# A residual kept in the output rows, and a final add made by an accumulating DMA

### What does this kernel compute?

```python
x = x + layernorm(linear_attention(layernorm(x), W_qkv) @ W_out.T * HD ** -0.5)     # called x2 in the kernel
x = x + layernorm(moe(layernorm(x)))   # 8 experts, top 2, plus a shared expert
```

### What does the change do?

The attention residual x2 is stored to the rows of out in place of x2_rows. The loads of x2 are gone, and so are the additions of the final stage. ScalarE makes three of a group's four normalised tiles and VectorE the fourth, both in the buffer of the sums; GpSimd then issues one DMA of 1 MB per group that adds the buffer to the rows of out. The end waits for these DMAs. GpSimd waits at the start of the final stage for the stores of x2, not for the loads.

```diff
@@ sync_program
-                        sp.dma_start(group_of(x2_g, b, i), x_in[b]).then_inc(s_x2s[b], 16)
+                        sp.dma_start(group_of(out_g, b, i), x_in[b]).then_inc(s_x2s[b], 16)
@@ sync_experts
-            def x2_load(h, m, u):
-                b, t = u // GT, u % GT
-                sp.dma_start(row_tile(x2r[h], m * 2 + b, t), tile_of(x2_g, b, m + h * (STEPS // 2), t)).then_inc(s_fin_x2, 16)
-            with sp.Fori(SPLIT_ROUNDS - 1, SPLIT_ROUNDS) as m:
-                for u in range(ROUND):
-                    tokens(m, u, u + 1)
-                    x2_load(1, m - (SPLIT_ROUNDS - 1), u)
-            sp.wait_ge(s_elo, EXPERTS * NP)
             whole = (SLOT_TILES - AHEAD) // ROUND
-            with sp.Fori(SPLIT_ROUNDS, whole) as m:
-                for u in range(ROUND):
-                    tokens(m, u, u + 1)
-                    x2_load(0, m - SPLIT_ROUNDS, u)
+            with sp.Fori(SPLIT_ROUNDS - 1, whole) as m:
+                tokens(m, 0, ROUND)
...
                 sp.dma_start(rows_of(acc, n), group_of(ffn_g, n % 2, n // 2)).then_inc(s_fin_acc[n % 2], 16)
-                for u in range(2 * n, min(2 * n + 2, ROUND)):
-                    sp.wait_ge(s_ey, 2 * TOK_TILES + n)
-                    x2_load(1, 1, u)
@@ sync_final
-            for n in range(GROUPS):
-                rows = rows_of(x2_of(n), x2_at(n))
-                for done, adds, a, z in ((s_fin_p, POOL_ADDS, 0, POOL_ADDS), (s_fin, GT - POOL_ADDS, POOL_ADDS, GT)):
-                    sp.wait_ge(done, n * adds + adds)
-                    alone(sp, "sp")
-                    sp.dma_start(group_of(out_g, n % 2, n // 2)[:, a:z], rows[:, a:z]).then_inc(s_fo, 16)
-            sp.wait_ge(s_fo, 32 * GROUPS)
+            for b in range(2):
+                sp.wait_ge(s_fo[b], 16 * STEPS)
             sp.wait_ge(s_scd, SLOT_TILES * 16)
@@ pool_final
-            def residual(n):
-                for t in range(POOL_ADDS):
-                    pool.wait_ge(s_fz, n * GT + t + 1)
-                    rows = row_tile(x2_of(n), x2_at(n), t)
-                    nc.gpsimd.tensor_tensor(rows, row_tile(acc, n, t), rows, ALU.add).then_inc(s_fin_p, 1)
-            pool.wait_ge(s_fin_x2, TOK_TILES * 16)
+            def add_to_out(n):
+                pool.wait_ge(s_fz, n * ACT_ROWS + ACT_ROWS)
+                pool.wait_ge(s_fzv, n * (GT - ACT_ROWS) + GT - ACT_ROWS)
+                alone(pool, "pool")
+                pool.dma_start(group_of(out_g, n % 2, n // 2), rows_of(acc, n), accum_op=ALU.add).then_inc(s_fo[n % 2], 16)
+            for b in range(2):
+                pool.wait_ge(s_x2s[b], STEPS * 32)
             make_rstd(0)
             make_rstd(1)
             for n in range(GROUPS):
-                residual(n)
+                add_to_out(n)
                 if n + 2 < GROUPS:
                     make_rstd(n + 2)
@@ act_final
-                for t in range(GT):
+                for t in range(ACT_ROWS):      # ACT_ROWS = 3
@@ vector_final
-            def residual(n):
-                for t in range(POOL_ADDS, GT):
-                    dve.wait_ge(s_fz, n * GT + t + 1)
-                    rows = row_tile(x2_of(n), x2_at(n), t)
-                    nc.vector.tensor_tensor(rows, row_tile(acc, n, t), rows, ALU.add).then_inc(s_fin, 1)
-            dve.wait_ge(s_fin_x2, TOK_TILES * 16)
+            def z_rows(n):
+                r = n % KINDS
+                for t in range(ACT_ROWS, GT):
+                    rows = row_tile(acc, n, t)
+                    nc.vector.tensor_scalar(rows, rows, mv[:, r, t, 0:1], rstd[:, r, t:t + 1], ALU.subtract, ALU.mult)\
+                        .then_inc(s_fzv, 1)
             measure(0)
             measure(1)
             for n in range(GROUPS):
                 shifts(n)
+                z_rows(n)
                 if n + 2 < GROUPS:
                     measure(n + 2)
-                residual(n)
```

More of the change, by code:

```diff
@@ L121, in scratch @@
         return nc.dram_tensor(name, shape, dt).ap()
-    x2_rows = scratch("x2_rows", [TOKENS, D])
     xn2_rows = scratch("xn2_rows", [TOKENS + PADS, 2 * D], F16)
@@ L136, in tile_of @@
         return view[b, bass.ds(i, 1), :, t, :].rearrange("o p d -> (o p) d")
-    x_g, x2_g, xn2_g, ffn_g, out_g = (by_group(r) for r in (x, x2_rows, xn2_rows, ffn_rows, out))
+    x_g, xn2_g, ffn_g, out_g = (by_group(r) for r in (x, xn2_rows, ffn_rows, out))
     with ExitStack() as ctx:
@@ L240, in build_program @@
         start("final", 0)
-        FIRST_HALF = GROUPS // 2
-        x2r = [wk[:, 0:FIRST_HALF * GT * D], part(ew, "final", (GROUPS - FIRST_HALF) * GT * D)]
         start("final", 2 * EXP)
         acc = part(ew, "final", GROUPS * GT * D)
-        assert FIRST_HALF * GT * D <= 2 * EXP and BATCH * GT * D <= EXP and at["final"] <= SH_END
+        assert at["final"] <= SH_END
         ident = sums[0][:, 0, 0:P]
@@ L1163, in build_program @@
         s_scd, s_yfree = sem("scatter_done"), sem("y_free")
[L1164 to L1167, removed]
+        s_fin_acc = [sem(f"final_sums_in{b}") for b in range(2)]
+        s_fst, s_fag, s_fve, s_frs, s_fnm, s_fz, s_fzv = (sem(k) for k in (
+            "final_stats", "final_aggr", "final_var_eps", "final_rstd", "final_shift", "final_z_act", "final_z_dve"))
+        s_fo = [sem(f"final_added{b}") for b in range(2)]
         LAST = SLOT_TILES - 1
@@ L1240, in sync_experts @@
                 sp.dma_start(rows_of(acc, n), group_of(ffn_g, n % 2, n // 2)).then_inc(s_fin_acc[n % 2], 16)
-                for u in range(2 * n, min(2 * n + 2, ROUND)):
-                    sp.wait_ge(s_ey, 2 * TOK_TILES + n)
-                    x2_load(1, 1, u)
         def sync_final(sp):
-            for n in range(GROUPS):
-                rows = rows_of(x2_of(n), x2_at(n))
-                for done, adds, a, z in ((s_fin_p, POOL_ADDS, 0, POOL_ADDS), (s_fin, GT - POOL_ADDS, POOL_ADDS, GT)):
-                    sp.wait_ge(done, n * adds + adds)
-                    alone(sp, "sp")
-                    sp.dma_start(group_of(out_g, n % 2, n // 2)[:, a:z], rows[:, a:z]).then_inc(s_fo, 16)
-            sp.wait_ge(s_fo, 32 * GROUPS)
-            sp.wait_ge(s_scd, SLOT_TILES * 16)
[L1255 to L1263, removed]
+            for b in range(2):
+                sp.wait_ge(s_fo[b], 16 * STEPS)
+            sp.wait_ge(s_scd, SLOT_TILES * 16)
+        ACT_ROWS = 3
         def rows_of(buffer, n):
@@ L1420, in measure @@
                 if n >= KINDS:
-                    dve.wait_ge(s_fz, (n - KINDS) * GT + GT)
+                    dve.wait_ge(s_fz, (n - KINDS) * ACT_ROWS + ACT_ROWS)
                 for t in range(GT):
```

### Where does the old version spend its time?

The page is one execution under the profiler, slowest core; times in us unless marked ns, Lnnn a source line. Parts: engine busy times, 40 slices in busy tenths (PEclk is TensorE's granted clock), DMA queues, the critical chain, the costliest instruction groups (busy, mean ns, idle before and its releaser), DMA issues.

```text
span 1741.5 us, 31758 instructions
## 1 busy us (share of the span) xinstructions
PE 1537.5 (88%) x11161; PEld 999.6 (57%) x11162; DVE 1065.3 (61%) x1910; ACT 673.5 (39%) x1072; POOL 577.3 (33%) x530
## 2 busy tenths in 40 slices
PE   3523999999999999999999999989999999999940
PEld 1212667667566666666766765766666666666620
DVE  6768776775586586477586576655355554443437
ACT  3124533443443443353444343324344444333305
POOL 2232224234133232332431421420334344444317
PEclk9766999999999999999999999999999999999975
DMA  8001102202101301210300221142355646555575
GB/s 362 1 0 72 34 30 56 65 18 68 56 24 39 87 21 42 79 29 18 102 24 24 70 59 46 62 144 97 70 129 128 134 80 156 125 131 115 111 251 193
DMA packets 71295, 145.88 MB, mean 84 GB/s; under 512 B 17936, under 2 KB 17936, under 8 KB 69648
## 3 DMA queue, kind: packets, MB, share of 16 engines
q1 hardware_dynamic: 52416, 103.13, 18.1%
q0 software_dynamic: 18768, 41.24, 11.9%
HBM read 91.32 MB, written 53.02 MB: 83 GB/s over the span
## 4 chain that ended last, share of the span: by engine, by line
PE 60%; DVE 16%; DMA 14%; issue 7%; ACT 2%; POOL 1%; POOLq 0%; DVEq 0%; ACTq 0%; SPq 0%
PE bank L1042 16%; PE bank L1043 16%; PE bank L1044 16%; DMA ffn_rows<-work,tok 13%; PE bank L1452 3%; PE bank L1454 3%; PE bank L1453 3%; DVE work L859 2%; DVE work L842 2%; PE bank L1051 2%; DVE work L747 1%; DVE expert_w L765 1%; PE bank L1462 1%; DVE bn_st L1423 1%; DVE expert_w L734 1%
## 5 line engine op out<-in xcount | busy, mean ns | idle before, releaser
L1042 PE MATMUL bank<-work,expert_w 128*128 128x256 f16 (+1 forms) x1792 | 533.4, 298 | 35.2 <-ACT expert_w L653 19.3
L1043 PE MATMUL bank<-work,expert_w 128*128 128x256 f16 (+1 forms) x1792 | 533.6, 298 | 0.0
L1044 PE MATMUL bank<-work,expert_w 128*128 128x256 f16 (+1 forms) x1792 | 533.0, 297 | 0.0
L1452 PE MATMUL bank<-expert_w,work 128*128 (+1 forms) x781 | 259.7, 333 | 6.6 <-DVE work L1393 5.4
L1454 PE MATMUL bank<-expert_w,work 128*128 (+1 forms) x781 | 259.6, 332 | 0.0
L1453 PE MATMUL bank<-expert_w,work 128*128 (+1 forms) x781 | 259.5, 332 | 0.0
L1042 PEld LDWEIGHTS bank<-work,expert_w 128*128 128x128 f16 x1792 | 176.2, 98 | 115.6 <-issue 20.2
L1043 PEld LDWEIGHTS bank<-work,expert_w 128*128 128x128 f16 x1792 | 176.0, 98 | 77.6 <-issue 4.3
L1044 PEld LDWEIGHTS bank<-work,expert_w 128*128 128x128 f16 x1792 | 176.2, 98 | 63.8 <-issue 4.4
L1283 POOL DMA_INDIRECT ffn_rows<-work,tok x71 | 120.8, 1701 | 263.3 <-issue 125.5
L693 ACT ACTIVATE expert_w<-bank,w_inv 128x256 f32<-128x256 f32 x176 | 82.3, 468 | 192.4 <-PE bank L1044 192.2
(11 more groups left out here) (194 smaller groups left out, 2410.7 us busy)
## 6 DMA issues: line engine op xcount, KB each, us to landing
expert_w<-w_gate_up_in SPq DMA_DIRECT2D x32, 352.0 KB, 3.1
work<-w_gate_up_in SPq DMA_DIRECT2D x8, 1408.0 KB, 6.7
work<-x_in SPq DMA_DIRECT2D x8, 1024.0 KB, 7.7
x_rows<-work SPq DMA_DIRECT2D x8, 1024.0 KB, 4.4
xn_rows<-work SPq DMA_DIRECT2D x8, 1024.0 KB, 4.4
ffn_rows<-expert_w SPq DMA_DIRECT2D x32, 256.0 KB, 2.1
expert_w<-ffn_rows SPq DMA_DIRECT2D x8, 1024.0 KB, 7.1
expert_w<-w_down_main_in SPq DMA_DIRECT2D x16, 256.0 KB, 2.5
```

Of the source, the lines that this page charges most:

```text
L1042: nc.tensor.matmul(bank, left[0], right[0], start=first, stop=False)
L1043: nc.tensor.matmul(bank, left[0], right[1], start=False, stop=False)
L1044: return nc.tensor.matmul(bank, left[1], right[0], start=False, stop=last)
L1452: nc.tensor.matmul(bank, left[0], right[0], start=first, stop=False)
```

### How long did it take before?

| quantity | value |
|---|---|
| median of 3 runs | 1742.36 us |
| the profiled execution's own time | 1743.32 us |
| its span in the trace | 1741.5 us |
| TensorE busy | 1537.5 us (88%) |
| VectorE, ScalarE, GpSimd busy | 1065.3, 673.5, 577.3 us |
| DMA, queue q1 (issued by SyncE) | 103.13 MB, 18.1% of 16 engines' span |
| DMA, queue q0 (issued by GpSimd) | 41.24 MB, 11.9% of 16 engines' span |

### What did the forecast say?

The prediction took the final stage from engine-bound to DMA-bound: first DMA at 1701 us, eight groups of 6.2 us and 2 us to land give 1752, against a span of 1741.5. It forecast 1753 us, 8 times in 10 between 1736 and 1776.

### Faster or slower?

Run time stayed within half a per cent, up by 0.31%.

| quantity | before | after |
|---|---|---|
| median | 1742.36 us (15 runs) | 1746.88 us (15 runs) |
| ratio, 95% interval | | 1.0031 [1.0021, 1.0041] |
| profiled execution: own time, span | 1743.32, 1741.5 us | 1750.63, 1748.9 us |
| GpSimd's first operation of the final stage | 1699.32 us | 1696.71 us |
| from it to the end of the span | 42.2 us | 52.2 us |

The kernel is a little slower: 0.31%, about 5.4 us by the ratio. The profiled execution of after is one of its longer ones, so its stages are compared, not its span. The final stage starts 2.6 us earlier and is 10 us longer.

The account below looks back on a forecast made before the run.

Parts of the forecast that it names:

- the case in which the engines stay the limit: Final stage: large accumulating DMAs near 300 GB/s, engines' 4 us a group the limit, end near 1735 us.
- The 3 us of gain: Before the final stage: without the last x2 loads beside the last scatters, the stage starts 3 us earlier.
- a start-up that stays: GpSimd's gap of 7.51 us before its first operation of the final stage, taken as unchanged by the edit.
- about 4 us a group: Final stage: with additions removed and one normalised tile added, VectorE takes some 4 us a group instead of 4.65.
- the DMA becomes the limit of the final stage: Accumulating DMAs at 6.2 us a group were to exceed the engines' 4 us.
- The step that was mis-sized: Rate of the final accumulating DMAs: 170 GB/s, 6.2 us a group; bounds 120 and 200 GB/s give 1773 and 1745.
- the guess that scatters were slower than the mix: Expert stage: scatters and gathers together 182 GB/s; scatters alone about 120 if gathers run like plain transfers.
- the prediction's sum: Final stage: first operation 1696.3, first DMA 1701, eight groups of 6.2 us, 2 us to land: 1752 us.
- The named way to not slower: Final stage: accumulating DMAs near 300 GB/s, end near 1735 us; chances faster 0.17, within 0.2% 0.11.

Follow-up runs that it names:

- the four variants: Changed kernel with plain final DMAs: 1728.08 us; with groups 4 to 7 plain: 1737.56; with x2 loads back: 1749.95; kernel before without x2 loads: 1737.55.

### Why the kernel became 5 us slower, and where the prediction stood

The main cause is the rate of the accumulating DMA. It adds 8.39 MB into HBM at 205 GB/s, while the same DMAs without the addition run at up to 421 GB/s. With the addition left out of the eight final DMAs, and nothing else changed, the kernel took 1728.08 us instead of 1746.88. The measured steps from the kernel before to the changed one are:

| step | effect |
|---|---|
| loads of the residual and the waits for them left out, nothing else | -3.8 us |
| then also no additions, three normalised tiles on ScalarE and one on VectorE, plain stores by GpSimd | -8.2 us (ratio 0.9978 to 0.9931) |
| then the stores made accumulating | +17.4 us (0.9931 to 1.0031) |
| sum | +5.4 us |

The differences of the first three rows have 95% margins of about 3 to 5 us each, the sum one of 1.7 us. With plain stores the changed kernel saves 12 us, more than the 6.5 us that the prediction gave the case in which the engines stay the limit (1735 us against a span of 1741.5). The addition did not vanish, it moved from two engines that took 4.65 us a group to DMA engines that take 5.1 us a group, and the other engines, now at 3.45 us, wait at the end for their queue to drain. The pace alone makes 3.7 of the 10 us that the final stage grew: 8.39 MB at 205 GB/s take 40.9 us, eight groups at 4.65 us took 37.2. The rest of the stage was 11.3 us against 5.0: the queue can begin only when the first group is through the engines (4.45 us), it lost about 3.2 us until it ran at its full rate, and about 3.6 us at its end.

The prediction, point by point:

- It took the final stage of before for engine-bound, at 4.65 us a group with the plain stores well below. Right: the DMA share there was 0.60.
- It put the first operation of the final stage at 1696.3 us and the first accumulating DMA at 1701. Measured 1696.71 and 1701.16. That these agree to 0.4 us is partly luck, since the start of the final stage varied by 5.3 us between profiles whose code up to there is the same. The 3 us of gain were of the right size by the times (3.8 us with the loads alone left out of the kernel before, 3.3 us lost with them put back into the changed one, each with a margin of 3 us or so; 0.6 to 2.3 us by the profiles), and the reason was half right. It said that the residual's last loads slowed the scatters beside them, one of which took 8.30 us instead of 4.82. Without these loads three of the last four scatters still took 9.23, 7.85 and 7.41 us, beside the 8 MB of sums that are loaded in that stretch. What the loads did cost was the scatters' place: with them each scatter still waited for the landing of the one before at 1638 us, some 3 us later than in the changed kernel, where they had caught up with TensorE's 6.31 us a tile.
- It took the 7.5 us of idle GpSimd in front of the final stage for a start-up that stays. Right: 7.4 us in the changed kernel, 7.8 to 8.1 in the four variants, and in the kernel before with the loads left out the DMA engines had been idle for over 4 us when it ended. The source view of before has what stands there, an instruction at the head of that code:

```profile
L1320 POOLq MODIFY_POOL_CONFIG  x2: 607/607/607, 1691.3 to 1691.3; - x2
```

The Trainium skill, in "GPSIMD Engine Reference", section 2.1 "Instruction dispatch", says that the first call to code freshly loaded by such an instruction pays an untraced load of approximately 6 us. By that rule the gap stays whatever the DMA queues do. The traces agree in kind, with 7.4 to 8.1 us from the end of the last scatter; which part of it is the load no run here took apart.

- It gave the engines about 4 us a group. Measured about 3.45. This hardly mattered, since the DMA was slower.
- It said that the DMA becomes the limit of the final stage. Right, and shown by taking the addition away.
- The step that was mis-sized is the rate: it took 170 GB/s, 6.2 us a group, and bounds of 120 and 200, from a stretch of the expert stage where scatters and gathers ran at 182 GB/s together per unit of share. Measured 205 GB/s, 5.1 us, just outside those bounds. The 182 held for the scatters too. The first line below is the kernel before from 1688 to 1700 us, where GpSimd's queue had only accumulating scatters and SyncE's loads ran beside them, the second the changed kernel from 1725 to 1740 us (packets, MB, share):

```profile
q0 software_dynamic: 198, 0.34, 15.8%
```

```profile
q0 software_dynamic: 1560, 3.10, 112.8%
```

Divided by share and time they give 179 and 183 GB/s. So an accumulating packet cost the same in a short scatter as in a long DMA, and the guess that scatters were slower than the mix was wrong. What the reading could not show is that the queue, kept full, would overlap its packets, to a share of about 1.12 here.

- Against that error stand two others. In the profiled execution the stage took 52.2 us, the prediction's sum gave it 55.7. The rate takes 8.7 us off (40.9 instead of 49.6 us for eight groups); the 3.2 us of start-up, which the sum did not have, and an end of about 3.6 us instead of 2 put half of it back. The forecast of 1753 us was 6 us above the 1746.88 measured, with the direction right and the time inside the range of 1736 to 1776. Some 3 of these 6 us are the end, at 1748.9 us of the span and not at 1752; the rest is in the main that the profiled execution was itself 3.8 us above the median.
- The named way to not slower, that large accumulating DMAs run near 300 GB/s, did not happen. They ran at 205.

The Trainium skill, in "DMA: Bandwidth & Descriptors", section "Rules for kernel authors", has a cast or an accumulation during a DMA issued from GpSimd. The trace agrees: all 8.39 MB are on GpSimd's queue. The same page of the Trainium skill, section "Measured (HBM→SBUF, 128 partitions, SWDGE, issued from GpSimd)", gives 425 GB/s for 16 MB; the plain stores of the kernel with half its groups accumulated reached 421 GB/s in the other direction.

### What carries over to other kernels?

An accumulating DMA is no free addition: in this kernel it moved 2 KB rows into HBM at half the rate of a plain store. At the very end, where the queue must run empty, that cost 17.4 us. From this one would look for a place where the DMA queue has slack for twice its bytes and other work hides the drain; no run here tried one. Before moving work onto the DMA engines compare us per group on both sides, 4.65 against 5.1 here, add the start and the drain of the queue, and read the DMA share of that stage, not that of the whole span. A rate worked out from a short stretch by its share is the rate at a share of 1; here the full queue ran at 1.12. Where the chain of waits ends before the span does, look at what the DMA queues still hold.

### What did the runs show of the hardware that was not expected?

- The rate of an accumulating DMA is steady and close to half of the plain one: 205 to 206 GB/s against 418 to 423, in one queue, at DMA shares of 1.12 and 1.03.
- The same 1 MB went out in packets of about 2 KB with the addition and about 4 KB without it (4353 packets for 8.62 MB, 2176 for 8.39 MB), and a packet took nearly as long in both, 0.179 and 0.163 us. A plain 2 KB packet of SyncE's stores took 0.082 us. Whether the addition or the smaller packets on GpSimd's queue make the difference no run took apart.
- GpSimd's issue of a 1 MB accumulating DMA took 1.32 us, of the plain one 0.79 us. While an accumulating one was being issued, the small addition behind it took 0.71 us, with a plain one 0.25. In the kernel before it took 0.65 us with no DMA issue near it, so the issue need not be the reason.
- The tail of the accumulating queue is ragged. The DMA view of the changed kernel for 1740 to 1750 us (0.25 us a slice) falls from 205 GB/s at 1744.75 us to nothing at 1746.5, and the span ends 2.4 us behind that (GB/s by slice):

```profile
GB/s 213 213 188 213 205 205 229 188 221 197 213 213 197 221 180 221 205 205 221 139 82 74 33 41 8 8 0 0 0 0 0 0 0 0 0 0 0 0 0 0
```
